# Four layers on eight cores: dummy matmuls around the first transposes, a different last quad of exponentials, and new orders of work on every engine

### Which function is being tuned?

```python
h = relu(layernorm(x)); x = x + mha(h, adj)      # layers 0 and 2
h = relu(layernorm(x)); x = x + gat(h, adj)      # layers 1 and 3

def mha(h):    # 6 heads of 64
    q, k, v = h @ Wq + bq, h @ Wk + bk, h @ Wv + bv
    probs = softmax(q @ k.T / 8 + where(adj, 0, -9e15))
    return (probs @ v) @ Wf + bf

def gat(h_in): # 12 heads of 32
    h = h_in @ W;  th = tanh(h)
    a = th @ w_src + (th @ w_dst).T
    a = where(adj, where(a >= 0, a, 0.2 * a), -999)
    y = elu(softmax(a) @ h + b)
    gate = sigmoid(h_in @ H_w.T + H_b)
    return gate * y + (1 - gate) * h_in
```

### Which lines change?

- Dummy work: before, 12 transposes of the identity wait for its load. After, VectorE fills 128 columns of `y` with ones first, TensorE multiplies them 14 times before it waits for the identity, and 4 times more between the transposes of the first two graphs and the first products.
- `p_norm` on VectorE: six operations, one a head, instead of one with a broadcast.
- Last turn (`n` = 15): the exponentials do not accumulate; VectorE sums the rows of each quad. `gate * (y - h) + x` is computed as `y * gate + (x - (h + 1) * gate)`, with the bracket made ahead (`y` is one too high in both, since the elu adds one).
- All five orders, all `BANKS` and the order of loads are new. Some calls change engine: on VectorE `qe` 7 to 19, `gpt_copy` 12 to 6, `m_h` 5 to 7, `pt_copy` 0 to 1, `round_cT` 3 to 5, `mix_in` 1 to 3, `p_norm` 6 to 7; on ScalarE `qe` 41 to 29, `gpt_copy` 36 to 42, `round_weights` 13 to 10, `m_hi` 13 to 15; on GpSimd `p_norm` 10 to 9, `mix_in` 15 to 13, `m_h` 11 to 9.

```diff
@@ new or changed operations
             def warm(n):
-                for _ in range(12):
-                    last = pe.transpose(bank("warm", 0)[:, 0:128], idf[:], idf[:])
-                last
+                for _ in range(14):
+                    last = pe.matmul(bank("warm", 0)[:, 0:N], y[:, 0:N], y[:, 0:N], start=True, stop=True)
+                last.then_inc(s["warm"], 1)
+            def warm_again(n):
+                for _ in range(4):
+                    last = pe.matmul(bank("warm1", 0)[:, 0:N], y[:, 0:N], y[:, 0:N], start=True, stop=True)
+                last.then_inc(s["warm1"], 1)
+            def fill_dummy():
+                dve.memset(y[:, 0:N], 1.0).then_inc(s["dummy"], 1)
             def p_norm(n):
-                dve.tensor_tensor(by_row(LA), by_row(LA), rden[:].unsqueeze(2).broadcast_to([128, MH, N]), ALU.mult).then_inc(s["p_norm_DVE"], 1)
+                for i in range(MH):
+                    last = dve.tensor_scalar(LA[:, i * N:(i + 1) * N], LA[:, i * N:(i + 1) * N], rden[:, i:i + 1], 0.0, ALU.mult, ALU.add)
+                last.then_inc(s["p_norm_DVE"], 1)
+            def z_exp_alone(q, n):
+                for a in range(4 * q, 4 * q + 4):
+                    head = LG[:, a * N:(a + 1) * N]
+                    last = act.activation(head, head, ACT.Exp, scale=-1.0, bias=neg_max[:, 1, a:a + 1])
+                last.then_inc(s["zq_exp"], 1)
+            def z_row_sums(q, n):
+                dve.tensor_reduce(den[:, 4 * q:4 * q + 4], quad(LG, q).rearrange("p (a n) -> p a n", a=4), AX.X, ALU.add).then_inc(s["zq_sum"], 1)
+            def t_gate(n):
+                dve.scalar_tensor_tensor(hM[:, 0, :], hG[:, n % HELD, :], 1.0, gate[:, n % GATES, :], ALU.add, ALU.mult).then_inc(s["t_gate"], 1)
+            def x_less(n):
+                pool.tensor_tensor(x1[:, n % B, :], x1[:, n % B, :], hM[:, 0, :], ALU.subtract).then_inc(s["x_less"], 1)
+            def mixed_last(n):
+                dve.tensor_tensor(ey[:], ey[:], gate[:, n % GATES, :], ALU.mult).then_inc(s["mixed_last"], 1)
@@ loads, first calls
             load_x(0)
+            load_x(1)
+            load_cols()
+            load_weights("q5", 0)
+            load_weights("q1", 0)
             load_ident()
-            load_x(1)
             load_weights("q2", 0)
...
@@ TensorE, first calls
+            pe.wait_ge(s["dummy"], 1)
+            warm(0)
+            pe.wait_ge(s["warm"], 1)
             pe.wait_ge(ident_in, 16)
-            warm(0)
             pe.wait_ge(s["m_h_DVE"], 1)
             m_hT(0)
-            pe.wait_ge(s["m_h_POOL"], 1)
+            pe.wait_ge(s["m_h_DVE"], 2)
             m_hT(1)
+            pe.wait_ge(s["m_hT"], 2)
+            warm_again(0)
+            pe.wait_ge(s["warm1"], 1)
             pe.wait_ge(s["m_lo"], 2)
-            qk(3, 0)
+            qk(5, 0)
...
@@ VectorE, last calls
             pv_norm(15)
+            dve.wait_ge(s["g_sigmoid_POOL"], 15)
+            t_gate(15)
             dve.wait_ge(s["y_exp"], 16)
             elu_plus(15)
             dve.wait_ge(s["w"], 16)
-            less_h(15)
-            dve.wait_ge(s["d_DVE"], 3)
-            mixed(15)
-            dve.wait_ge(s["mixed"], 16)
+            mixed_last(15)
+            dve.wait_ge(s["x_less"], 1)
+            dve.wait_ge(s["mixed_last"], 1)
             mix_in(15)
@@ TensorE, last calls
+            pe.wait_ge(s["z_max"], 47)
+            pe.wait_ge(s["zq_exp"], 1)
+            gpt_ps(0, 15)
+            pe.wait_ge(s["gc_ACT"], 14)
             gcT_ps(14)
-            pe.wait_ge(s["z_exp"], 47)
+            pe.wait_ge(s["zq_exp"], 2)
             gpt_ps(2, 15)
-            gpt_ps(0, 15)
-            pe.wait_ge(s["z_exp"], 48)
+            pe.wait_ge(s["zq_exp"], 3)
             gpt_ps(1, 15)
...
```

More of the change, by code:

```diff
@@ L414, in p_norm, with mask_edges @@
                 last.then_inc(s["p_norm_POOL"], 1)
+            def mask_edges(n):
+                pool.tensor_scalar(no_edge[:, n % 2, :], adj8[:, n % B, :], -1.0, 1.0, ALU.mult, ALU.add).then_inc(s["no_edge_POOL"], 1)
             def less_h(n):
@@ L449, in _ @@
-            pool.wait_ge(s["m_var_DVE"], 3)
-            m_rstd(2)
-            bias_mask(0)
+            pool.wait_ge(w_in["q4"], 16)
+            round_weights("q4", 0)
+            pool.wait_ge(w_in["q3"], 16)
+            round_weights("q3", 0)
+            pool.wait_ge(s["m_mv"], 3)
+            m_var(2)
+            pool.wait_ge(s["m_var_POOL"], 2)
+            m_rstd(2)
+            pool.wait_ge(w_in["v0"], 16)
+            round_weights("v0", 0)
+            pool.wait_ge(s["m_shift_DVE"], 3)
@@ new lines, in _ @@
+            rest_weights("h1", 0)
+            pool.wait_ge(s["hi_ACT"], 6)
+            rest_weights("h0", 0)
+            pool.wait_ge(w_in["g1"], 16)
+            round_weights("g1", 0)
+            pool.wait_ge(s["m_var_DVE"], 2)
+            m_rstd(4)
+            pool.wait_ge(s["hi_POOL"], 8)
+            rest_weights("g1", 0)
+            pool.wait_ge(s["m_mv"], 6)
+            m_var(5)
+            pool.wait_ge(s["m_var_POOL"], 4)
+            m_rstd(5)
+            pool.wait_ge(s["hi_ACT"], 7)
@@ new lines, in _ @@
+            g_rstd(0)
+            m_rstd(6)
+            bias_mask(2)
+            m_shift(5)
+            pool.wait_ge(s["m_shift_POOL"], 2)
+            m_h(5)
+            pool.wait_ge(w_in["q5"], 32)
+            round_weights("q5", 1)
+            rest_weights("q3", 1)
+            pool.wait_ge(s["m_mv"], 8)
+            m_var(7)
+            pool.wait_ge(s["m_var_POOL"], 5)
+            m_rstd(7)
+            xb(2)
+            rest_weights("q5", 1)
+            xb(4)
+            xb(5)
@@ new lines, in _ @@
+            pool.wait_ge(s["hi_ACT"], 8)
+            rest_weights("q2", 1)
+            pool.wait_ge(vec_in[0][3], 16)
+            pool.wait_ge(s["g_th"], 1)
+            g_prod(1, 0)
+            pool.wait_ge(vec_in[0][2], 16)
+            g_prod(0, 0)
+            pool.wait_ge(s["g_var_DVE"], 1)
+            g_rstd(1)
+            pool.wait_ge(adj_in[1], 16)
+            bias_mask(4)
+            m_h(6)
+            pool.wait_ge(s["g_hi3_DVE"], 1)
+            g_rest1(0)
+            pool.wait_ge(s["g_rest1_POOL"], 1)
@@ L627, in _ @@
+            xb(8)
+            rest_weights("v1", 1)
+            pool.wait_ge(s["p_rden"], 7)
+            p_norm(6)
+            pool.wait_ge(s["g_th"], 5)
+            g_prod(1, 4)
+            pool.wait_ge(w_in["v0"], 32)
+            round_weights("v0", 1)
             pool.wait_ge(s["m_mv"], 10)
             m_var(9)
-            pool.wait_ge(s["hi_POOL"], 9)
-            rest_weights("o1", 1)
-            pool.wait_ge(s["m_var_POOL"], 5)
+            g_prod(0, 4)
+            pool.wait_ge(s["m_var_POOL"], 7)
@@ new lines, in _ @@
+            pool.wait_ge(s["g_th"], 6)
+            g_prod(1, 5)
+            pool.wait_ge(s["g_mv"], 7)
+            g_var(6)
+            g_prod(0, 5)
+            pool.wait_ge(s["g_var_POOL"], 6)
+            g_rstd(6)
+            pool.wait_ge(s["m_mv"], 11)
+            m_var(10)
+            pool.wait_ge(s["g_rstd"], 7)
+            g_shift(6)
+            pool.wait_ge(s["g_sd"], 6)
+            g_hi3(5)
+            pool.wait_ge(s["m_var_POOL"], 8)
+            m_rstd(10)
+            pool.wait_ge(s["g_hi3_POOL"], 5)
@@ L667, in _ @@
+            g_rest1(5)
+            pool.wait_ge(s["g_rest1_POOL"], 5)
+            g_mid3(5)
+            pool.wait_ge(s["g_mid3"], 6)
+            g_rest2(5)
+            pool.wait_ge(s["g_rest2_POOL"], 5)
+            g_sd3(5)
+            p_norm(7)
+            pool.wait_ge(s["mixed"], 4)
+            mix_in(3)
             mask_edges(5)
             bias_mask(9)
-            pool.wait_ge(s["mixed"], 3)
-            mix_in(2)
-            xf(5)
-            pool.wait_ge(s["g_th"], 6)
-            g_prod(1, 5)
@@ L1226, in _ @@
[L1226 removed]
+            act.wait_ge(s["gc_ps"], 1)
+            gc_copy(0)
+            act.wait_ge(s["pv_rden"], 1)
+            z_exp(0, 1)
+            act.wait_ge(s["z_max"], 5)
+            z_exp(1, 1)
             act.wait_ge(s["h_ps"], 3)
             g_th(2)
[L1229 removed]
+            act.wait_ge(s["z_max"], 6)
             z_exp(2, 1)
[L1231 removed]
+            act.wait_ge(s["g_shift_POOL"], 3)
+            g_h(3)
+            act.wait_ge(s["gpt_ps"], 4)
@@ L1258, in _ @@
+            z_small(2, 2)
+            act.wait_ge(s["pv_norm"], 2)
             y_exp(1)
             act.wait_ge(s["z_masked"], 8)
-            z_small(2, 2)
+            z_small(0, 2)
+            act.wait_ge(s["c_ps"], 6)
+            round_cT(5)
+            qe(4, 3)
+            act.wait_ge(s["z_masked"], 9)
+            z_small(1, 2)
+            act.wait_ge(s["qk"], 20)
+            qe(1, 3)
             act.wait_ge(s["z_max"], 7)
@@ L1370, in _ @@
+            z_small(1, 5)
+            act.wait_ge(s["z_max"], 16)
+            z_exp(2, 5)
+            act.wait_ge(s["z_max"], 17)
+            z_exp(0, 5)
             act.wait_ge(s["z_max"], 18)
```

(259 more changed lines are left out.)

3027 lines of the change are left out of this document (1373 added, 1654 removed), and 43 rows, old and new, of the table BANKS.

### Where does the old version spend its time?

How to read it: one execution, slowest core, us unless ns; L and a number is a source line. 1 busy time by engine, 2 the same in 40 slices (tenths; PEclk the granted TensorE clock), 3 DMA queues, 4 the chain that set the end, 5 groups by cost and what they waited for, 6 DMA issues and landing times.

```text
span 305.4 us, 7407 instructions; the slowest of 8 cores (301.9 to 305.4 us)
## 1 busy us (share of the span) xinstructions
PE 273.7 (90%) x2492; PEld 240.2 (79%) x2492; DVE 270.7 (89%) x1011; ACT 244.8 (80%) x858; POOL 221.3 (72%) x397
## 2 busy tenths in 40 slices
PE   3799999999999999999899999999999999975461
PEld 3699889798888898989798898979898878763350
DVE  2746999899989998999899999999899988999973
ACT  1436765699969999799789997889799989997861
POOL 2995999761989989986988788966684549775320
PEclk9999999999999999999999999999999999999755
DMA  6993787200000002000000000000000000000001
GB/s 149 244 210 95 196 232 211 64 3 0 3 0 2 1 2 80 1 3 0 2 0 3 3 0 2 0 3 2 2 26 2 28 2 2 26 27 3 26 26 52
DMA packets 16741, 13.25 MB, mean 43 GB/s; under 512 B 2240, under 2 KB 16704, under 8 KB 16704
## 3 DMA queue, kind: packets, MB, share of 16 engines
q1 hardware_dynamic: 16704, 12.79, 15.8%
HBM read 11.21 MB, written 1.57 MB: 42 GB/s over the span
## 4 chain that ended last, share of the span: by engine, by line
PE 32%; POOL 28%; DVE 26%; ACT 8%; issue 3%; DMA 2%; SPq 0%; POOLq 0%; DVEq 0%; ACTq 0%
PE psum L2827 11%; PE psum L2848 8%; POOL LA L413 5%; DVE LG L1854 5%; PE psum L2902 5%; POOL prod L375 4%; DVE psum L1848 4%; DVE LA L1777 3%; POOL w_lo L345 3%; POOL x L368 3%; DVE sd L1829 2%; PE psum L2820 2%; PE psum L2898 2%; ACT LA L1051 2%; PE psum L2908 2%
## 5 line engine op out<-in xcount | busy, mean ns | idle before, releaser
L1082 ACT ACTIVATE LG<-LG,neg_max 128x128 f32<-128x128 f32 x192 | 74.4, 397 | 2.4 <-DVE neg_max L1854 2.2
L1854 DVE CUSTOM_DVE_ANT_0 LG<-psum,LG 128x128 f32<-128x128 f32 x192 | 43.6, 284 | 0.3
L1051 ACT ACTIVATE LA<-LA,neg_max 128x128 f32<-128x128 f32 x96 | 37.2, 395 | 2.2 <-DVE neg_max L1777 1.9
L1082 ACT ACTIVATION_READ_ACCUMULATOR LG<-LG,neg_max 128x1 f32 x192 | 37.6, 196 | 0.0
L1848 DVE COPY_PREDICATED_SCALAR psum<-no_edge,no_edge_score 128x512 f32 x48 | 34.1, 745 | 1.8 <-PE psum L2898 1.5
L2902 PE MATMUL psum<-idf,LG 128*128 128x128 f32 x192 | 30.5, 293 | 4.5 <-ACT LG L1082 3.6
L413 POOL TENSOR_SCALAR LA<-LA,rden 128x128 f32<-128x128 f32 x60 | 23.0, 404 | 12.4 <-DVE rden L1785 12.3
L375 POOL TENSOR_TENSOR prod<-th,vec 128x384 f32<-128x384 f32 x27 | 27.7, 1041 | 5.9 <-ACT th L1068 5.8
L2902 PEld LDWEIGHTS psum<-idf,LG 128*128 128x128 f32 x192 | 23.4, 150 | 8.3 <-ACT LG L1082 4.6
L2848 PE MATMUL psum<-hT_hi,w_hi 128*128 128x256 f32 x144 | 27.2, 299 | 1.2 <-DVE hT_lo L1767 1.2
L1074 ACT ACTIVATE LG<-psum 128x512 f32<-128x512 f32 x43 | 25.0, 595 | 3.5 <-DVE psum L1848 3.3
(11 more groups left out here) (138 smaller groups left out, 844.3 us busy)
## 6 DMA issues: line engine op xcount, KB each, us to landing
stage<-w_hg SPq DMA_DIRECT2D x8, 288.0 KB, 6.2
vec<-vecs SPq DMA_DIRECT2D x12, 192.0 KB, 7.4
stage<-w_vf SPq DMA_DIRECT2D x6, 288.0 KB, 5.1
x<-x SPq DMA_DIRECT2D x8, 192.0 KB, 5.5
out<-x SPq DMA_DIRECT2D x8, 192.0 KB, 1.9
stage<-w_qk SPq DMA_DIRECT2D x6, 192.0 KB, 5.9
LG<-w_qk SPq DMA_DIRECT2D x4, 192.0 KB, 5.2
PTG<-w_qk SPq DMA_DIRECT2D x2, 192.0 KB, 5.9
```

Of the source, the lines that this page charges most:

```text
L1051: last = act.activation(head, head, ACT.Exp, scale=-1.0, bias=neg_max[:, 0, h:h + 1], accum_out=rsum[:, h:h + 1])
L1082: last = act.activation(head, head, ACT.Exp, scale=-1.0, bias=neg_max[:, 1, a:a + 1], accum_out=den[:, a:a + 1])
L1854: last = dve.tensor_tensor_reduce(head, bank(f"z{q}", n)[:, a % 4 * N:(a % 4 + 1) * N], head, -1.0, HUGE, ALU.add, ALU.min, neg_max[:, 1, ...
```

### How fast was the old version?

| | |
|---|---|
| time, median of 3 runs | 306.71 us (306.24 to 307.38) |
| profiled execution: its time, and its span | 307.19 us, 305.4 us |
| spans of the eight cores | 301.9 to 305.4 us |
| busy: TensorE, weight loads | 273.7 us (90%), 240.2 us (79%) |
| busy: VectorE, ScalarE, GpSimd | 270.7 us (89%), 244.8 us (80%), 221.3 us (72%) |
| chain that ended last | PE 32%, POOL 28%, DVE 26%, ACT 8%, issue 3%, DMA 2% |
| granted TensorE clock, 40 slices | full up to the 37th, then 0.7, 0.5, 0.5 |
| exponentials of graph attention | 192 at 397 ns, each with an accumulator read of 196 ns |
| division of probabilities, VectorE and GpSimd | 1190 ns for all six heads, 404 ns for one head |

### What was expected?

TensorE was taken to bound the kernel nearly everywhere. From 306.7 us, head -0.8 and tail -2.0 gave 303.9; 0.5 us added for the reordered middle made 304.4 us, range 300.8 to 308.2.

### Faster or slower?

New time over old: 1.0326, so slower.

The changed kernel takes 316.66 us (315.93 to 317.55), beside 306.57 us for the kernel before; the ratio is 1.0326, 95% interval 1.0287 to 1.0365. It is 10 us slower. The profiled execution's slowest core has a span of 314.2 us, the cores lie between 308.3 and 314.2 us.

A forecast was written before the change was run, and what follows sets the result against it.

The forecast's parts named there:

- six operations of 0.2 us against one of 1.19 us, no difference: VectorE's normalising head by head: six operations, about 0.2 us each with overhead, against one of 1.19 us; no difference in time.
- The other side: Middle, 50 to 270 us: new orders double TensorE's 6.3 us idle time, giving about 310 us; slower had chance 0.21.
- Head, -0.8 us: Start of the kernel: the second graph's chain gets ready sooner, so TensorE's products start earlier and shift everything; -0.8 us.
- the second graph's load and normalisation come earlier: Head: load issued one place earlier, normalisation from GpSimd (1.27 us) to VectorE (0.495 us), partly lost again; within -0.8 us.
- the dummy matmuls run in a wait and cost nothing: Head: the dummy matmuls were counted at no cost, since they run in a wait.
- Tail, -2.0 us: End of the kernel: -1.4 us from transposes and exponentials together, and 0.57 us from the subtraction leaving the chain; -2.0 us.
- twelve transposes in three groups: Tail: one block of 2.57 us is split, only four transposes, about 0.9 us, follow the last exponentials; shares -1.4 us.
- exponentials without accumulator reads: Tail: without reads of 196 ns each, four in the last quad, the exponentials end 0.8 us earlier; shares -1.4 us.
- the subtraction off the chain: Tail: the subtraction ahead of the last product, 0.57 us, leaves the chain.
- TensorE bounds the kernel: Nearly everywhere: TensorE is busy 213.68 of 220 us from 50 to 270 us, so only its idle times can shrink.

### Why was the prediction wrong?

**The main cause.** The changed kernel is 10 us slower because VectorE's division of the probabilities was cut from one operation into six. Each operation of this kind, between SBUF operands, waits for the GpSimd operation that is running, so that one of 0.27 us lasts up to 1.45 us here, and GpSimd is at work beside most of them in the first 80 us: it splits weights there and has elementwise work. The first four divisions took 17.29 us together, with one operation each 5.46 us, and TensorE stood still for up to 3.7 us behind one. With the division alone put back the kernel took 305.49 us, a ratio of 0.9938 to the kernel before, where the changed kernel has 1.0326: the division costs 11.9 us, all the rest gains 1.9 us. In the kernel before, the same division by head alone cost 4.3 us. With the division in two operations of three heads the kernel took 307.30 us, 2.3 us more than with one. Six of the other kind, `tensor_tensor`, were as slow as six `tensor_scalar` (317.52 and 316.66 us), so it is their number and not their kind.

**The step that failed: "six operations of 0.2 us against one of 1.19 us, no difference".** The size of an undisturbed operation was nearly right: late in the kernel, with GpSimd idle, six take 1.26 us. What was wrong is that the durations were taken as fixed, whatever GpSimd does beside them: the first four times, six operations took 2.6 to 5.6 us. The trace of the kernel before held the warning: its one operation ranges from 0.935 to 1.657 us, which is one wait of 0.7 us. Six operations have six such chances, and the change put them where TensorE waits.

**The other side was named, but for the wrong reason and too small.** About 310 us was the case in which the new orders put waits into the middle and double TensorE's idle time of 6.3 us there. With one division in them the new orders do not do that: from 50 to 270 us TensorE idles 8.0 us on the slowest core, 1.7 us more than in the kernel before, and in the first 30 us it does 25.78 us of work instead of 22.57 us. The kernel is then faster than before.

**Head, -0.8 us: the sign was right, the term was mis-sized, and its cause was mostly another.** The prediction had the second graph's load and normalisation come earlier, and put the dummy matmuls at nothing. The first products started at 9.3 to 10.6 us on seven of the eight cores of the kernel with one division, 10.1 to 11.7 us before. But "the dummy matmuls run in a wait and cost nothing" missed that they bring something. With 1 and 1 instead of 14 and 4 of them the kernel with one division took 306.67 us, 1.7 us more: three products then start 0.64 us apart instead of 0.35 us until 14 to 16 us. The kernel before starts at that slower pace too, at a granted clock of 0.50 where its trace has a record: its first 54 products took 7.8 to 9.2 us on the eight cores, and those of the changed kernel 6.4 to 6.6 us. They aren't free, either: on the core whose identity came last, the first transposes started at 8.53 us, the granted clock was 0.50 from 9 to 12 us, the four later dummies took 2.08 instead of 1.16 us, and the products started at 11.93 us. It is the slowest core of that execution, at 303.3 us.

**Tail, -2.0 us: less than half of it arrived.** The prediction counted on twelve transposes in three groups, on exponentials without accumulator reads, and on the subtraction off the chain. From the first of the last twelve exponentials to the end, the kernel with one division takes 15.6 us on every core. The kernel before takes 16.2 to 16.4 us on five cores, and 15.2 us on the three whose granted clock was back at 1.00 for the last products. With the reads and the subtraction put back the kernel with one division took 305.13 us, beside 305.49 us without them; by the mean over the cores they cost 0.7 us. Two terms were off. The subtraction did leave the chain (0.57 us), but its replacement on GpSimd made VectorE's operation beside it 1.21 us instead of 0.56 us long, so it was given back at once. And the accumulator reads were priced at their duration of 196 ns; they overlap the next exponential, of which four take 1.27 us without reads and follow each other every 0.38 us with them, so that the last of four ends 0.3 to 0.4 us earlier, not 0.8 us. The split of the transposes did shorten the chain: the last of them end 1.2 us after the last exponential, where it was 1.8 to 1.9 us. No run put that back by itself.

**What held.** TensorE bounds the kernel: the waits in front of it, and the pace of its first products, account for the differences. Dropping the stretched divisions gave back 11.9 us, about the 12.5 us that TensorE had waited.

**What stays open.** That a VectorE operation waits for GpSimd rests on the traces, in which 147 of 147 such operations end just after the GpSimd operation that they started in, and on the growth of the time with the number of operations; no kernel was run in which GpSimd rests during the early divisions. Of the 1.9 us that the rest of the change gains, the dummies account for 1.7 us. What is left for the last turn, the orders and the loads together is 0.2 us, which is within the measurement, so single gains and losses among them are not told apart.

### To carry to other kernels

Count how often VectorE starts an operation on SBUF while GpSimd is busy, not only how long the operations are: one wide operation waits once, six narrow ones up to six times, each until GpSimd's operation ends. Read the longest duration of a group beside its median; a spread such as 0.935 to 1.657 us for identical work is a wait inside the operation, and no view of idle time shows it. Work moved to GpSimd at the end of the chain can cost VectorE more beside it than it saves.

### What did the runs show of the hardware?

- A VectorE operation of 128 columns between SBUF operands takes 274 ns with GpSimd idle and up to 1449 ns beside GpSimd; in `tensor_tensor` form 277 and 1514 ns.
- The profile books that wait as busy time: VectorE's 285.1 us are 8.9 us above those of the kernel with one division (276.2 us), for the same arithmetic.
- Such an operation that starts inside one of GpSimd ends 0.08 to 0.13 us after it (147 of 147 in the changed kernel); an operation of 128 columns that reads PSUM stays at or below 295 ns beside GpSimd.
- TensorE's pace in the first products nearly doubled with dummy matmuls ahead of them (0.64 to 0.35 us for three). In the kernel before, the same products run at 0.64 us for three at a granted clock of 0.50 and at 0.34 us at 1.00. Where the trace has no clock record yet, the profile shows 1.00.
- Behind TensorE's stops of 3.7 us in the changed kernel the granted clock of the stretch from 50 to 75 us was 0.86, where it is 1.00 in the kernel before. What these dips cost by themselves was not isolated.
